# Splat parameters moved ahead of the experts, center blocks behind the first products with W2, distances in five fp32r passes

### Which function is being tuned?

```
ms = sigmoid(movement_scale_param[0]) * 0.1
centers = base_centers + center_deltas * ms
scales = clip(exp(log_scales), 0.0001, 2.0)
amps = exp(log_amps)
eff_amps = amps * (amps > 0.02)
inv_var = 0.5 / (scales ** 2 + 1e-08)
c_sq = sum(centers ** 2, -1)
def splat_weights(tok):                     # tok: q or k, 8 heads of 64
    d2 = sum(tok ** 2, -1) + c_sq - 2 * einsum('bthd,hsd->bths', tok, centers)
    return exp(-d2 * inv_var) * eff_amps
qw, kw = splat_weights(q), splat_weights(k)
logits = einsum('bihs,bjhs->bijh', qw, kw) / max(temperature[0], 0.1)
attn = softmax(logits, axis=2)
```

### Which lines change?

The exponentials and the chain of 15 small operations on the parameters move in front of the loop over the experts. The center blocks are built after the first four HW products have been added, and are split into a high and a low fp32r half. The d2 step becomes five fp32r passes: ones on the high and the low half of the squares, and three passes of the centers on the values. For that ScalarE writes value and square side by side, copies both to a high half, and GpSimd subtracts for the low half, in rings of four. The scaling by the amplitude and the cast of the weights move from VectorE to ScalarE.

```diff
 # GpSimd, behind the additions to the residual
+            for i in range(4 * PAIRS):
+                pool.wait_ge(sq_hi, i + 1)
+                pool.tensor_tensor(split_sq[:, i % 4, 1], raw_sq[:, i % 4], f32(split_sq[:, i % 4, 0]), ALU.subtract).then_inc(sq_lo, 1)
 # TensorE, d2
-                    emptied(pe, "p", side, c, th)
+                    pe.wait_ge(sq_lo, i + 1)
                     o = open_bank(*step)
-                    pe.matmul(o, onesblk, qsq[:, g % 2, 1, w], start=True, stop=False)
-                    close(pe.matmul(o, cblk[:, c, :], qsq[:, g % 2, 0, w], start=False, stop=True))
+                    pe.matmul(o, onesblk[:, :], split_sq[:, i % 4, 0, 1], start=True, stop=False)
+                    pe.matmul(o, onesblk[:, :], split_sq[:, i % 4, 1, 1], start=False, stop=False)
+                    close(mm3(o, [at_[:, c, :] for at_ in centers], [split_sq[:, i % 4, v, 0] for v in range(2)], False, True))
 # ScalarE
             act.activation(tail[:, 1], tail[:, 1], ACT.Exp).then_inc(lexp_done, 1)
+            act.wait_ge(par_in, 64)
+            act.activation(par[:, 2:4, :], par[:, 0:2, :], ACT.Exp).then_inc(par_exp, 1)
+            act.activation(par[:, 9, 0:1], par[:, 8, 0:1], ACT.Exp, scale=-1.0).then_inc(par_exp, 1)
...
             deviation(2, 2)
-            act.wait_ge(par_in, 64)
-            act.activation(par[:, 2:4, :], par[:, 0:2, :], ACT.Exp).then_inc(par_exp, 1)
-            act.activation(par[:, 9, 0:1], par[:, 8, 0:1], ACT.Exp, scale=-1.0).then_inc(par_exp, 1)
...
                 if step[0] == "p":
-                    act.activation(qsq[:, g % 2, 0, w], at(*step), ACT.Copy)
-                    act.activation(qsq[:, g % 2, 1, w], at(*step), ACT.Square).then_inc(evicted[bank_of[step]], 1)
+                    act.activation(raw_sq[:, i % 4, 0], at(*step), ACT.Copy)
+                    act.activation(raw_sq[:, i % 4, 1], at(*step), ACT.Square).then_inc(evicted[bank_of[step]], 1)
+                    emptied(act, *step)
+                    act.activation(split_sq[:, i % 4, 0], raw_sq[:, i % 4], ACT.Copy).then_inc(sq_hi, 1)
...
+                    w = pring[:, i % 4, 0:HALF]
+                    act.activation(w, at(*step), ACT.Exp,
                                    bias=par[:, 5, c:c + 1], scale=par[:, 4, c:c + 1]).then_inc(evicted[bank_of[step]], 1)
+                    emptied(act, *step)
+                    if side == "q":
+                        link(act.activation(w, w, ACT.Identity, scale=par[:, 6, c:c + 1]))
+                    act.activation(pring[:, i % 4, HALF:2 * HALF].bitcast(F32R), w, ACT.Copy).then_inc(wh_ready, 1)
 # VectorE: the 15 operations on par and ctr now stand here, before the experts' loop
+            dve.wait_ge(par_exp, 2)
+            link(dve.tensor_scalar(par[:, 2, :], par[:, 2, :], 1e-4, 2.0, ALU.max, ALU.min))
...
+            link(dve.scalar_tensor_tensor(ctr[:, 2], ctr[:, 1], par[:, 9, 0:1], ctr[:, 0], ALU.mult, ALU.add))
             for e in range(EXPERTS + 1):
...
             normalise(2, 2, lambda t: xres[:, t, :])
-            dve.wait_ge(par_exp, 2)
...
-            dve.tensor_tensor(csquare, flat, flat, ALU.mult).then_inc(blk_ready, 1)
             for hh in range(2):
...
                         dve.tensor_tensor(xres[:, s, :], at(*name), xres[:, s, :], ALU.add).then_inc(evicted[bank_of[name]], 1)
+                    if hh == 0 and th == 0:
+                        link(dve.memset(cblk, 0.0))
+                        link(dve.memset(f32(onesblk), 0.0))
...
+                        link(dve.tensor_tensor(csquare, flat, flat, ALU.mult))
+                        link(dve.tensor_copy(centers[0][:, :, :], cblk))
+                        dve.tensor_tensor(centers[1][:, :, :], cblk, f32(centers[0]), ALU.subtract).then_inc(blk_ready, 1)
 # VectorE, weights of a d2 step
-                emptied(dve, *step)
+                dve.wait_ge(wh_ready, i + 1)
-                if side == "q":
-                    link(dve.tensor_scalar(w, w, par[:, 6, c:c + 1], None, ALU.mult))
-                link(dve.tensor_copy(wh, w))
```

More of the change, by code:

```diff
@@ L344, in build @@
         xT = [sb(f"xT{i}", [P, 2, C, HALF], F32R) for i in range(2)]
+        kst_at = -(-nc.sbuf_base // 32) * 32
         kst = sb("kst", [P, K_COLS])
@@ L349, in build @@
         rowa, rowb = rows[:, 0:D], rows[:, D:2 * D]
+        agg_at = -(-nc.sbuf_base // 32) * 32
         agg = sb("agg", [P, T, EA])
@@ L405, in build @@
         sums = rows[0:EA + 1, :]
-        qsq = xn[:, :, :].rearrange("p (r v a) d -> p r v (a d)", r=2, v=2)
+        raw_sq = xn[:, :, :].rearrange("p (r v) d -> p r v d", v=2)
+        split_sq = nc.alloc_sbuf_tensor_at("split_sq", [P, 4, 2, 2, HALF], F32R, offset=arena_at + 4 * AW)
+        centers = [nc.alloc_sbuf_tensor_at("centers_hi", [P, PAIRS, P], F32R, offset=arena_at + 4 * 4 * AW),
+                   nc.alloc_sbuf_tensor_at("centers_lo", [P, PAIRS, P], F32R, offset=agg_at)]
+        onesblk = nc.alloc_sbuf_tensor_at("ones_blocks", [P, P], F32R, offset=kst_at + 4 * K_IOTA)
         staging = [wraw[:, 0, :], wraw[:, 1, :]] + [xn[:, TH * i:TH * (i + 1), :].rearrange("p t d -> p (t d)") for i in range(2)]
@@ L420, in build @@
         cblk = agg[:, :, :].rearrange("p (c a) e -> p c (a e)", c=PAIRS)
-        onesblk = kst[:, K_IOTA:K_IOTA + P]
         mxh = key[:, 0:8 * T].bitcast(F32).rearrange("p (c j b t) -> p c j b t", c=2, j=2, b=2)
@@ L528, in build @@
         st_ready = sem("st_ready")
+        sq_hi = sem("squares_hi")
+        sq_lo = sem("squares_lo")
+        wh_ready = sem("weights_hi")
         mx_ready = sem("mx_ready")
@@ L543, in build, with side_number, side_step @@
         out_sent = sem("out_sent")
+        def side_number(step):
+            _, side, c, th = step
+            return 4 * c + 2 * "qk".index(side) + th
+        def side_step(kind, i):
+            return (kind, "qk"[i // 2 % 2], i // 4, i % 2)
         def finished(eng, *name):
@@ L1176, in _ @@
                     _, side, c, th = step
-                    g = 2 * c + "qk".index(side)
-                    emptied(pe, "p", side, c, th)
+                    i = side_number(step)
+                    pe.wait_ge(sq_lo, i + 1)
                     o = open_bank(*step)
-                    w = slice(th * HALF, (th + 1) * HALF)
-                    pe.matmul(o, onesblk, qsq[:, g % 2, 1, w], start=True, stop=False)
-                    close(pe.matmul(o, cblk[:, c, :], qsq[:, g % 2, 0, w], start=False, stop=True))
+                    pe.matmul(o, onesblk[:, :], split_sq[:, i % 4, 0, 1], start=True, stop=False)
+                    pe.matmul(o, onesblk[:, :], split_sq[:, i % 4, 1, 1], start=False, stop=False)
+                    close(mm3(o, [at_[:, c, :] for at_ in centers], [split_sq[:, i % 4, v, 0] for v in range(2)], False, True))
                 elif step[0] == "L":
@@ L1480, in _ @@
                     _, side, c, th = step
-                    g = 2 * c + "qk".index(side)
+                    i = side_number(step)
                     finished(act, *step)
-                    if c > 0:
-                        finished(act, "d2", side, c - 1, th)
-                    if g == 0:
+                    if i >= 4:
+                        finished(act, *side_step("d2", i - 4))
+                    if i == 0:
                         act.wait_ge(rows_added, 2 * T)
-                    w = slice(th * HALF, (th + 1) * HALF)
-                    act.activation(qsq[:, g % 2, 0, w], at(*step), ACT.Copy)
-                    act.activation(qsq[:, g % 2, 1, w], at(*step), ACT.Square).then_inc(evicted[bank_of[step]], 1)
+                    act.activation(raw_sq[:, i % 4, 0], at(*step), ACT.Copy)
+                    act.activation(raw_sq[:, i % 4, 1], at(*step), ACT.Square).then_inc(evicted[bank_of[step]], 1)
+                    emptied(act, *step)
+                    act.activation(split_sq[:, i % 4, 0], raw_sq[:, i % 4], ACT.Copy).then_inc(sq_hi, 1)
                     if step == ("p", "q", PAIRS - 1, 1):
@@ L1499, in _ @@
                         act.wait_ge(st_ready, i - 3)
-                    act.activation(pring[:, i % 4, 0:HALF], at(*step), ACT.Exp,
+                    w = pring[:, i % 4, 0:HALF]
+                    act.activation(w, at(*step), ACT.Exp,
                                    bias=par[:, 5, c:c + 1], scale=par[:, 4, c:c + 1]).then_inc(evicted[bank_of[step]], 1)
+                    emptied(act, *step)
+                    if side == "q":
+                        link(act.activation(w, w, ACT.Identity, scale=par[:, 6, c:c + 1]))
+                    act.activation(pring[:, i % 4, HALF:2 * HALF].bitcast(F32R), w, ACT.Copy).then_inc(wh_ready, 1)
                 elif step[0] == "V1":
@@ L1943, in _ @@
                 dve.scalar_tensor_tensor(xres[:, t, :], xn[:, t, :], c_e[:, t:t + 1], xres[:, t, :], ALU.mult, ALU.add).then_inc(res_ready, 1)
+            dve.wait_ge(par_exp, 2)
+            link(dve.tensor_scalar(par[:, 2, :], par[:, 2, :], 1e-4, 2.0, ALU.max, ALU.min))
```

(27 more changed lines are left out.)

### Where does the old version spend its time?

One profiled execution on the slowest core, in us unless ns is written; L12 is line 12 of the kernel. 1 busy time (PEld: TensorE's weight loads), 2 busy tenths in 40 slices (PEclk: granted clock), 3 DMA queues, 4 the chain that ended last, 5 costly groups with the idle time before them and its releaser, 6 DMA issues. The chain is left out here.

```text
span 932.6 us, 11487 instructions
## 1 busy us (share of the span) xinstructions
PE 812.6 (87%) x4042; PEld 574.4 (62%) x4042; DVE 644.4 (69%) x1228; ACT 339.7 (36%) x516; POOL 63.4 (7%) x60
## 2 busy tenths in 40 slices
PE   5788999999999970795869999988887999999788
PEld 3576788888778840563557778544454445546564
DVE  7546777667749556598872323688877888885876
ACT  2232334332114221475211113322313887884240
POOL 3000000000000005012280000000000000000010
PEclk9979999999999985798679999999998999999999
DMA  4814132210302323997310202000000100000002
GB/s 169 232 48 155 41 97 69 69 58 2 119 0 91 118 89 103 282 376 240 108 52 1 91 0 91 1 0 2 1 2 11 38 0 2 0 1 1 7 1 90
DMA packets 48152, 66.63 MB, mean 71 GB/s; under 512 B 4268, under 2 KB 22460, under 8 KB 48095
## 3 DMA queue, kind: packets, MB, share of 16 engines
q1 hardware_dynamic: 43903, 56.22, 18.5%
q0 software_dynamic: 2384, 6.92, 2.3%
q10 hardware_dynamic: 1808, 2.75, 0.8%
HBM read 56.38 MB, written 9.50 MB: 71 GB/s over the span
## 5 line engine op out<-in xcount | busy, mean ns | idle before, releaser
L855 PE MATMUL bank<-xT,slot 128*128 128x512 f32 (+1 forms) x248 | 105.4, 425 | 6.5 <-DVE xT L1584 5.8
L855 PE MATMUL bank<-slot 128*128 128x512 f32 (+1 forms) x212 | 87.7, 414 | 13.8 <-DVE slot L1586 8.2
L856 PE MATMUL bank<-xT,slot 128*128 128x512 f32 (+1 forms) x248 | 97.6, 393 | 0.0
L857 PE MATMUL bank<-xT,slot 128*128 128x512 f32 (+1 forms) x248 | 97.5, 393 | 0.0
L1319 ACT ACTIVATE slot<-bank 128x512 fp32r<-128x512 f32 (+3 forms) x60 | 33.9, 589 | 155.4 <-PE bank L1098 67.1
L2083 DVE TENSOR_REDUCE key<-bank 128x2 f32<-128x1024 f32 x64 | 75.3, 1219 | 14.7 <-PE bank L1158 14.7
L856 PE MATMUL bank<-slot 128*128 128x512 f32 (+1 forms) x212 | 84.3, 397 | 0.0
L857 PE MATMUL bank<-slot 128*128 128x512 f32 (+1 forms) x212 | 83.9, 396 | 0.0
L855 PE MATMUL bank<-slot,xT 128*128 128x512 f32 (+1 forms) x192 | 78.8, 410 | 4.2 <-DVE arena L2146 2.8
L856 PE MATMUL bank<-slot,xT 128*128 128x512 f32 (+1 forms) x192 | 76.1, 396 | 0.0
L857 PE MATMUL bank<-slot,xT 128*128 128x512 f32 (+1 forms) x192 | 75.9, 395 | 0.0
(11 more groups left out here) (309 smaller groups left out, 1570.0 us busy)
## 6 DMA issues: line engine op xcount, KB each, us to landing
arena<-in_ewT SPq DMA_DIRECT2D x16, 1024.0 KB, 13.1
arena<-in_edge_attr SPq DMA_DIRECT2D x16, 512.0 KB, 3.9
wraw<-in_qkvT SPq DMA_DIRECT2D x3, 1024.0 KB, 5.0
expert_rows<-rows SPq DMA_DIRECT2D x1, 2560.0 KB, 13.5
wraw<-in_L_ffn_expert_b POOLq DMA_DIRECT2D x16, 160.0 KB, 5.8
expert_results<-wraw ACTq DMA_DIRECT2D x16, 160.0 KB, 5.7
xn<-in_x SPq DMA_DIRECT2D x4, 512.0 KB, 6.5
wraw<-in_L_mix_w_qkv SPq DMA_DIRECT2D x2, 1024.0 KB, 7.7
```

Source lines behind the costliest of these rows:

```text
L855: pe.matmul(out, L[1], R[0], start=start, stop=False, **kw)
L856: pe.matmul(out, L[0], R[0], start=False, stop=False, **kw)
L857: return pe.matmul(out, L[0], R[1], start=False, stop=stop, **kw)
```

### How long did it take before?

| what | before |
|---|---|
| TensorE busy | 812.6 us (87%) |
| VectorE busy | 644.4 us (69%) |
| ScalarE busy | 339.7 us (36%) |
| GpSimd busy | 63.4 us (7%) |
| first H block, its last high half ends | 470.94 us |
| last transposes before HW start, and take | 470.14 us, 1.91 us |
| VectorE idle in front of the first expert's rows | 11.94 us, until 379.07 us |
| one d2 step without logits, start to start | 1.72 us (581.28 to 583.00) |
| GpSimd addition of 128x512 f32 | 1.34 us (mean of 8) |
| activation table load before the parameters' exponentials | 1.28 us |
| stretch of the splat loop with logits | about 591 to 712 us |

### Faster or slower?

The kernel now needs 1.5% less time.

The kernel after the change took 921.53 us (median; 920.11 to 923.95) beside 936.3 us for the kernel before on the same chip: a ratio of 0.9851 with a 95% interval of 0.9833 to 0.9869, or 14.8 us faster. The forecast was 918.5 us with a range of 911 to 926. The profiled execution took 920.11 us, its span is 918.3 us.

The account below looks back on a forecast made before the run. TensorE was taken as the limit in the first layer-2 block until VectorE makes it wait, VectorE in the distance steps beside the logits. 936.8 - 10 - 8 = 918.8 us, stated as 918.5; range 911 to 926 us.

Parts of the forecast that it names:

- TensorE's idle 8.24 us in front of the first product with W2 and its slow restart, 10 us: First layer-2 block: TensorE's 8.24 us idle and about 2 us of half-clock restart go, 10 us gained.
- The chain is free in front of the experts, where VectorE waits: Before the experts: the 8.1 us parameter chain fits where VectorE idled 11.94 us waiting for expert rows.
- Eight microseconds in the splat loop, by taking the weights' scaling and cast off VectorE: Splat loop beside the logits: VectorE limits distance steps; scaling and cast go to ScalarE, 8.0 us off VectorE.
- The first pair, which has no logits beside it, forecast as even: First pair of the splat loop: shorter distances gain 1 us, an activation table load loses about 1 us.
- The table load alone, forecast as 1 us: Splat loop: an activation table load moves next to the first exponential and costs about 1 us.
- The strongest way to the other side: Splat loop: GpSimd's sixteen subtractions (42 us) cost over 1.5 us per distance step, ending about 943 us; chance of slower 0.02.

### Why was the prediction right?

The forecast of 918.5 us, 10 us from the first H block and 8 from the splat loop, came out at 921.5, inside the range. The main cause of the measured gain is that VectorE's chain of small operations on the splat parameters, and the center blocks behind it, no longer stand between the normalisation and the first low halves of H: the H stage, from the first product of H to the products on the squared centers, shrank from 112.14 to 101.87 us in the traces, 10.3 of the 14.3 us between the two spans. With these two moves alone, and the splat loop untouched, the kernel took 924.7 us where the kernel before took 934.53. The loop gave 2.9 us. The remaining 1.1 us passed before either stage and is scatter: traces of kernels with the same instructions up to there begin the H stage anywhere from 455.35 to 459.31 us. So the total was near in part by luck: one of the two terms held, the other came to little more than a third, and 1.1 us came from neither.

- **TensorE's idle 8.24 us in front of the first product with W2 and its slow restart, 10 us.** Right in size and in mechanism. In the kernel after TensorE has no wait between its transposes and the first product with W2, and the clock stays at 1.00, its higher level of 2.4 GHz, where it had fallen to 0.50 behind the idle time. What the forecast didn't say is that one move was nearly enough: with the parameter chain moved alone that stage took 102.10 us, with the center blocks moved alone 104.37.
- **The chain is free in front of the experts, where VectorE waits.** Right. VectorE still waits 9.46 us for the expert's rows behind it, and the chain took 3.4 us there (364.98 to 368.42) instead of 8.1: GpSimd runs no additions beside it there, and an operation on 128x4 that took 1.15 us beside them takes 0.17.
- **Eight microseconds in the splat loop, by taking the weights' scaling and cast off VectorE.** This term was mis-sized: the loop became 2.9 us shorter (143.11 to 140.23). Its mechanism held where nothing came between. Three pairs of heads have logits beside them; the first two gained 3.2 and 3.4 us, more than a third of 8 each. With both moves alone they took 28.98 and 30.30 us, with scaling and cast on ScalarE as well 26.08 and 27.47, and with the five passes too, which is the kernel after, 25.78 and 26.95. With the passes but scaling and cast left on VectorE they took 28.83 and 30.33. So nearly all of it is VectorE's relief, as forecast. Three things took the rest.
- **The split of Lv, not counted.** The forecast charged GpSimd's subtractions only to the distance steps that wait for them. In the last pair two of them met VectorE's split of Lv, the weight of the V products that follow: it took 4.33 us instead of 2.28, TensorE idle 4.08 us behind it (2.03 before), then a mean clock of 0.72 over ten microseconds. The pair gained nothing (31.23 before, 31.79 after). With one wait added, so that the first of the two runs after the split, the split took 2.28 us again and the pair 29.43. The Trainium skill, page "SBUF — State Buffer", section "Who interferes with whom", says that a VectorE instruction with two SBUF inputs contends with a GpSimd instruction that reads SBUF, and that the port pair they share is an exclusive lock. The trace agrees: the split ended 2.14 us after GpSimd's subtraction did, and the maxima, read from PSUM, kept 1.22 us beside GpSimd.
- **The first pair, which has no logits beside it, forecast as even.** It became 1.8 us longer. The forecast had GpSimd's subtractions as the limit there; it was ScalarE, with its copies, the table load (1.28 us) and the scaling and casts in one queue, and TensorE waited 2.85 us for it. The table load alone, forecast as 1 us, cost 0.8: with the two moves and nothing else this pair took 22.35 us instead of 21.52. With the table loaded early and this pair's scaling and cast on VectorE, it took 22.13 us where the kernel after took 23.31. The Trainium skill's page "ScalarE: Activation LUTs", section "What ACT_TABLE_LOAD costs", gives 1,283 ns for the load and the trace has 1.28 us; of the drain of 1,380 ns that the page adds, this load shows nothing: it starts 0.02 us behind the end of the copy before it, and the exponential 0.01 us behind the load.
- **The clock beside the V products.** In this last stretch of the loop TensorE waits 1.98 us before a transpose of the maxima, in the kernel before as well. In the profiled execution of the kernel after the clock fell behind this wait (0.70 over five microseconds), in that of the kernel before it did not: the stretch took 31.86 us instead of 30.53, 1.3 us that the change is not known to cause.
- **The strongest way to the other side**, GpSimd's sixteen subtractions costing 1.5 us in every distance step, did not come. They took 39.2 us in all, and once logits run beside, the trace shows no distance step that waits for one.

The losses at Lv and in the first pair could be had back: with the one wait added, the table loaded early and the first pair's scaling and cast on VectorE the kernel took 913.7 us beside 934.37, part of it a clock that fell less often. With some logit steps moved from each pair's distance steps into its product steps as well, so that TensorE is the limit nearly throughout, it took 911.71.

### What carries over to other kernels?

Count a new operation on an engine against everything that shares a resource with it, not only against those who wait for its result: sixteen subtractions on GpSimd cost next to nothing where their results were waited for, and 2.4 us at the one large VectorE operation that they met (the last pair's 31.79 us against 29.43 with the subtraction held back, the lower clock behind the wait included). Where VectorE sets the pace in some steps and TensorE in others, moving work off one of them pays only in its own steps, and shorter matmuls pay little until the work is dealt so that TensorE is the limit: the five passes gave 0.3 and 0.5 us a pair here, and were worth 5 to 6 us of the whole time once logit steps had moved from the distance steps into the product steps. And when an operation in front of a wait is moved away, ask whether it or its neighbour is enough: here either did most of the work alone.

### What did the hardware show that had not been expected?

- The clock after a short idle time is not settled by its length. Behind idle times of 1.98 us in front of the same transpose TensorE kept a granted clock of 1.00 in the kernel before and in that with chain and center blocks moved, and fell, to a mean of 0.83 over ten microseconds, in that with the chain moved alone (1.97 us). Over all traces of the study with these waits it fell behind four of twelve of 1.97 to 1.99 us, four of seven of 2.03 us, and all four of 4.08 us. It is worth 1 to 2.5 us of the loop from one profiled kernel to the next. What decides it was not tried.
- On operations within SBUF VectorE and GpSimd took turns by whole instructions: in the kernel that left the split of Lv to GpSimd, a VectorE subtraction of 0.75 us took 3.56 as GpSimd was 1.55 us into one of 4.57. One long GpSimd operation is thus worse for short VectorE operations than several short ones could be; that was not tried.
- ScalarE took 0.72 us for a scaling in SBUF (128x512) that VectorE does in 0.48, and the kernel was still faster with it, since ScalarE had the time.
